# TensorE does the fifth slot step ahead of the last sequence's output projection, while the other engines keep their order

## The diff under test

TensorE walks a list of its own, in which `("s", 4, 0)`, the fifth slot step, stands behind `("scale", 7, 1)` and ahead of the four `("proj", 7, t)`. The scale tasks have no TensorE part. VectorE, ScalarE and GpSimd walk `TAIL` as before, with the fifth slot step behind the projection and its statistics (`norm`). No instruction is added or removed.

```diff
--- before.py
+++ after.py
@@ -252,7 +252,7 @@
             for task in self.at1[u, t]:
                 self.tensor1_task(e, w, *task)
         self.tensor1_values(e, w, *before)
-        for kind, unit, index in TAIL:
+        for kind, unit, index in TAIL_PE:
             if kind == "s":
                 self.tensor2_slot(e, w, unit)
             else:
@@ -774,6 +774,8 @@
         ("proj", 7, 0), ("proj", 7, 1), ("proj", 7, 2), ("proj", 7, 3), ("norm", 7, 0), ("s", 4, 0), ("apply", 7, 0), ("s", 5, 0), ("turn0", 7, 0), ("turn1", 7, 0),
         ("s", 6, 0), ("s", 7, 0), ("s", 8, 0), ("s", 9, 0)]
 
+TAIL_PE = TAIL[:11] + [("s", 4, 0)] + [task for task in TAIL[11:] if task != ("s", 4, 0)]
+
 FIRST_QUERIES, EXPERT_QUERIES = 3, 14
```

## The computation

```python
# first attention, 16 heads of width 16, per sequence
out = jnp.einsum('bhnm,bhmd->bhnd', attn, enhanced_v)
out = out.transpose(0, 2, 1, 3).reshape(Bx, Nx, Cx)
return out @ Wproj + bproj
...
x = _layernorm(x + _L0_attn_ref(x, ...), axis=-1)
# first feed-forward: 16 slot queries attend to the 512 tokens of each sequence
q = jnp.broadcast_to(slot_query, (Bx, NS, D))
o = q + _mha(q, x, x, d_Wq, d_bq, d_Wk, d_bk, d_Wv, d_bv, d_Wo, d_bo)
# then one expert per slot: u, g = silu(h @ W1 + b1), silu(h @ Wg + bg); y = (u * g) @ W2 + b2
# then the tokens attend to the slots, residual, layer norm; then the second block
```

## Where the time went without the edit

| what | value |
|---|---|
| median of 3 runs | 2345.55 us |
| all runs | 2345.80, 2345.55, 2341.17 us |
| span of the profiled execution | 2341.6 us |
| TensorE busy | 2246.9 us, 96% |
| VectorE busy | 1636.6 us, 70% |
| ScalarE busy | 1254.6 us, 54% |
| mean granted TensorE clock | 0.987 |
| span 580 to 590 us: TensorE busy, granted clock | 1.57 us, 0.78 |
| span 590 to 600 us: TensorE busy, granted clock | 10.00 us, 0.87 |

### Profiler output for the unedited kernel

The page is one execution under the profiler, slowest core; times in us unless marked ns, Lnnn a source line. Parts: engine busy times, 40 slices in busy tenths (PEclk is TensorE's granted clock), DMA queues, the critical chain, the costliest instruction groups (busy, mean ns, idle before and its releaser), DMA issues.

```text
span 2341.6 us, 42494 instructions
## 1 busy us (share of the span) xinstructions
PE 2246.9 (96%) x16306; PEld 1318.2 (56%) x16306; DVE 1636.6 (70%) x4252; ACT 1254.6 (54%) x2823; POOL 731.8 (31%) x730
## 2 busy tenths in 40 slices
PE   7999999998898999989899999999999999999998
PEld 3333333333633867666566666666666666666665
DVE  6788888896511845668776677677767777787763
ACT  4666666665221622247666656655655666566640
POOL 3343323321020411244433333333333333333321
PEclk7999999999998999999999999999999999999999
DMA  7454334335288020000000000000001000000001
GB/s 239 152 156 126 111 118 121 113 91 183 79 364 355 2 91 19 28 19 22 6 6 6 3 4 6 6 1 33 15 6 53 6 15 23 20 6 24 21 23 40
DMA packets 68617, 158.44 MB, mean 68 GB/s; under 512 B 6256, under 2 KB 49120, under 8 KB 63936
## 3 DMA queue, kind: packets, MB, share of 16 engines
q1 hardware_dynamic: 65856, 146.55, 17.8%
q0 software_dynamic: 2560, 9.18, 1.7%
HBM read 116.39 MB, written 35.13 MB: 65 GB/s over the span
## 4 chain that ended last, share of the span: by engine, by line
PE 74%; DVE 13%; DMA 4%; ACT 4%; issue 3%; POOL 2%; SPq 0%; POOLq 0%; DVEq 0%; ACTq 0%
PE banks L2057 10%; PE banks L2035 7%; PE banks L1916 6%; PE banks L1930 5%; PE banks L232 4%; PE banks L272 4%; PE banks L245 4%; PE banks L2017 3%; PE banks L1960 3%; PE banks L1975 3%; PE banks L1439 2%; DVE arena L481 2%; PE banks L1942 2%; PE banks L298 2%; DMA arena<-in_e_Wg 2%
## 5 line engine op out<-in xcount | busy, mean ns | idle before, releaser
L481 DVE TENSOR_REDUCE arena<-banks 128x1 f32<-128x512 f32 x512 | 322.8, 682 | 61.1 <-PE banks L232 60.2
L393 ACT ACTIVATE arena<-banks 128x512 f32<-128x512 f32 x512 | 280.3, 596 | 137.3 <-PE banks L245 134.9
L2057 PE MATMUL banks<-arena 128*128 128x512 f32 x640 | 293.2, 595 | 1.0 <-DVE arena L2242 1.0
L2139 ACT ACTIVATE arena<-arena 128x256 f32<-128x256 f32 (+1 forms) x512 | 286.6, 563 | 5.0 <-DVE arena L2248 4.5
L2395 POOL TENSOR_TENSOR arena<-arena 128x512 f32<-128x512 f32 x128 | 162.8, 1272 | 379.9 <-DVE arena L2279 379.9
L1916 PE MATMUL banks<-arena 128*128 128x512 f32 x512 | 241.6, 594 | 2.8 <-DVE arena L2279 2.8
L232 PE MATMUL banks<-arena 96*128 96x512 bf16 x512 | 203.1, 400 | 12.4 <-DVE arena L481 8.9
L245 PE MATMUL banks<-arena 128*128 128x512 bf16 x512 | 193.2, 383 | 2.9 <-ACT arena L393 2.2
L2391 POOL TENSOR_TENSOR arena<-arena 128x16 f32<-128x16 f32 x64 | 189.4, 2959 | 5.4
L2111 ACT ACTIVATE arena<-arena 128x256 f32<-128x256 f32 (+1 forms) x256 | 102.1, 472 | 162.9 <-DVE arena L2224 162.9
L2057 PEld LDWEIGHTS banks<-arena 128*128 128x128 f32 x640 | 115.7, 190 | 126.5 <-issue 116.3
(11 more groups left out here) (304 smaller groups left out, 4231.8 us busy)
## 6 DMA issues: line engine op xcount, KB each, us to landing
arena<-in_e_W SPq DMA_DIRECT2D x16, 2048.0 KB, 15.7
arena<-stacks SPq DMA_DIRECT2D x64, 384.0 KB, 4.7
arena<-in_e_Wg SPq DMA_DIRECT2D x8, 2048.0 KB, 17.6
stacks<-arena SPq DMA_DIRECT2D x32, 384.0 KB, 2.5
stacks<-arena SPq DMA_DIRECT2D x32, 256.0 KB, 2.9
arena<-dens POOLq DMA_DIRECT2D x32, 256.0 KB, 4.8
arena<-in_xT SPq DMA_DIRECT2D x8, 512.0 KB, 8.6
stacks<-arena SPq DMA_DIRECT2D x32, 128.0 KB, 2.7
```

Source lines behind the costliest of these rows:

```text
L393: e.activation(ex[:, j], self.psum[:, self.exp_bank1(k)], ACT.Exp).then_inc(s["a_e"], 1)
L481: e.tensor_reduce(split(self.maxima[n % 2][:, 0:16], TILES, UNIT)[:, t, j:j + 1], self.psum[:, k % 3], AX.X, ALU.max, negate=True).then_in ...
L2057: i = e.matmul(bank, weights[:, c], self.hT[:, c], start=c == 0, stop=c == 1)
L2139: k = e.activation(pr[:, h, at:], pr[:, h, at:], ACT.Exp, bias=mx[:, h:h + 1], scale=rn[:, h:h + 1], accum_out=den[:, h:h + 1])
```

## Expected

The prediction took a chain over DMA and VectorE as the bound, with TensorE idle 8.43 us until sequence 7 was scaled. Base 2345.55 us less 5.1 us saved gave about 2340.4 us, range 2337.0 to 2344.5.

## Timing with the edit

The kernel needs nearly the same time, 0.31% less.

The changed kernel took 2337.28 us (median of 14 runs, 2335.13 to 2343.29) beside 2343.34 us for the kernel before (14 runs). The ratio is 0.9969, with a 95% interval of 0.9960 to 0.9977: faster by 0.31%, that is 5.4 to 9.4 us. The two medians differ by 6.06 us, the two profiled spans by 5.0 us (2341.6 and 2336.6). The quotient of the two medians is 0.9974, so the ratio puts the gain some 1.2 us above their difference.

The account below looks back on a forecast made before the run.

Parts of the forecast that it names:

- The base of the sum: Whole kernel: 2345.55 us as the time before the change, from which the saving of 5.1 us was taken.
- The saving of 5.1 us: Sixth slot step: first transposes at 598.8 instead of 603.96 us, TensorE about 5.1 us ahead, 3.7 if the projection stays slow.
- The clock term: Projection without the gap: clock stays high, matmuls faster than 5.23 us, VectorE's additions and statistics end about 1.4 us earlier.
- The projection starts when it did: Projection of sequence 7: the moved fifth step ends at 588.8 us, ahead of 589.40, so the start is not delayed.
- The 4.2 us of VectorE's chain: Fifth slot step behind the projection: VectorE's first addition to the end of its first normalisation takes about 4.2 us.
- short waits: TensorE before and inside the sixth slot step: short waits expected while about 5.1 us ahead; no size given.
- The lead reached the end: After the sixth step: TensorE bounds the next steps and its progress releases expert weights' DMA, so the lead should last.
- The way to a slower kernel: Fifth step at reduced clock in the gap delays projection and VectorE's chain; ends near 2348.5 us; slower by over 0.2%: 0.03.

## Looking back

### Why the prediction was right about the mechanism and off in the size

The main cause of the measured outcome: before, TensorE stood idle for 6.8 to 8.4 us until VectorE had scaled the last sequence, and then ran the projection behind it at the low clock for 1.6 to 2.8 us more than it needs. The change puts 7.8 us of ready work into that wait, the fifth slot step on TensorE. Not all of it is won, since VectorE does its own part of that step only behind the projection and keeps TensorE waiting once more, for 2.0 us and then 0.3 or 1.4 us. Over two traces of the changed kernel and three of the one before, the stretch from the fourth slot step's product to the last turn shrank from a mean of 32.3 us to 26.5 us, by 5.7 us; with the wait filled by useless matmuls instead it shrank by 2.1 us. Whole kernels ran at 0.9969 (0.9960 to 0.9977) in one comparison and 0.9975 (0.9963 to 0.9987) in another.

Point by point:

- **The base of the sum, 2345.55 us, was too high.** This is the step that failed and spoiled the forecast time. It was the median of three runs, which lay 4.6 us apart; 14 runs of the same kernel had a median of 2343.34 us and 35 others 2343.25. The forecast, 2340.4 us, was therefore only 2.9 us under the 2343.34 us that the kernel before took, where the medians differ by 6.1 us. The time measured, 2337.28 us, lies at the very edge of the range of 2337.0 to 2344.5.
- **The saving of 5.1 us was a little small.** The mean lead in the stretch is 5.7 us, in the first pair of traces 5.9 us. That it came this near is in part luck: against the two further traces of the kernel before, the changed kernel starts the projection 0.8 us later, where the forecast had no delay, and the clock's share is 1.1 to 1.4 us larger than forecast, so the two errors offset each other.
- **The clock term, 1.4 us, was sized from one trace and too small.** The projection's 16 matmuls took 5.07 us up to the next work in that trace and 6.00 and 6.28 us in two more, against 3.45 us at the high clock, so the term is 1.6 to 2.8 us. With the gap filled by useless matmuls and nothing moved, it was won alone: the projection took 3.45 us and the stretch 2.1 us less. That is 2.1 of 5.7 us, so most of the gain in the stretch is the moved work and not the clock; the time of that kernel, a ratio of 0.9993 (0.9980 to 1.0005), is too coarse to show either. The Trainium skill, TensorE: Matmul & The Clock Gate, section "What's actually happening", says that the default state is throttled and that activity releases it, with 1.2 and 2.4 GHz as the two states; the traces agree, with a granted 0.50 behind the gap and 1 where the gap was filled.
- **"The projection starts when it did" held to within 0.8 us.** Counted from the start of the fourth step's product it started at 12.04 us in the first trace of before, at 11.22 us in both of the changed kernel. Two further traces of the kernel before had it at 10.39 us. The order of the program does not explain this; the moment at which the inverse denominators land varies: of the 1.65 us between the first two traces of before, 0.64 us lie in the issue and the rest in the transfer, which took 8.63, 7.62 and 7.37 us in the three traces from GpSimd's first issue to VectorE's first scaling. In the two further traces most of the earlier start was lost again, as more of the projection ran at the low clock. In the changed kernel the fifth slot step sets the start instead (11.22 us in both traces, with the scaling at 6.58 and 6.32 us), and a landing earlier than these brings nothing.
- **The 4.2 us of VectorE's chain, and that it keeps part of the gap, was right.** From the first addition to the transposes it released, it was 4.13 us (592.73 to 596.86). Leaving the product of the fifth step, 3.45 us of TensorE's work, behind the projection made the stretch only 1.1 us longer; letting VectorE and ScalarE do the step early as well made it 1.6 us shorter.
- **The "short waits" were not free.** TensorE waited 2.02 us, and in one of two traces the granted clock fell to half behind that wait, which cost 0.4 us; in the other it stayed at 1. The prediction had no term for this.
- **The lead reached the end, with noise of its own.** From the last turn to the first large product of the token attention (L1002 in the first kernel) it was 158.8, 157.9 and 157.9 us in the traces of before, 160.7 and 157.9 us in those of the changed kernel. The 160.7 us hold a wait of 3.06 us for expert weights, but the third trace of before holds one of 2.94 us at the same matmuls and took 157.9 us all the same. What differs is the granted clock: behind the wait it was 0.50 from 742 to 744 us and again from 752 to 754 us in the first trace of the changed kernel, and 1.00 all through in the third of before. The 32 matmuls behind the wait took 3.25 and 1.93 us. So no loss in the weight stream is seen, and it is mostly this slow clock in one trace that leaves the first pair's spans only 5.0 us apart.
- **The way to a slower kernel did not come.** It had the fifth step at a reduced clock in the gap, delaying the projection. The step ran at the high clock throughout (granted 1.00 from 580 to 590 us), with no idle time ahead of it.

What stays open is why the ratio of the first comparison, 7.3 us at its centre, is above the 5.7 us of the traces; its interval of 5.4 to 9.4 us holds them, and so does the second one, 3.0 to 8.7 us. The difference of the medians, 6.1 us, is closer.

### What to carry to other kernels

Where the chain that ends a wait runs over DMA and another engine, give the idle in-order engine any later work whose inputs are ready, and count the gain as the wait minus what the other engines, still in the old order, put back behind it. Letting those engines do the work early too shortened the stretch by a further 1.6 us here, which the whole time did not show. Price a TensorE gap as its idle time plus the slow matmuls behind it, from more than one trace. For a change of a quarter of a per cent, take the base from many runs: here three runs put it 2.2 us too high, which was nearly half of the saving.

### What the runs showed of the hardware

An earlier end of a wait did not bring an equally earlier end of the work behind it: with the landing 1.65 us earlier, the stretch was only 0.45 to 0.73 us shorter, since the 16 matmuls of the projection then took 6.16 and 6.45 us instead of 5.23 at a clock that rose no sooner.

The same wait of 2.02 us, behind the same work, was followed by a granted clock of 0.58 in one trace of the changed kernel and of 1.00 in the other. Further on, waits of 3.06 and 2.94 us at the same matmuls were followed by 0.50 in one trace and 1.00 in another. Behind a wait of 2.80 us, with the fifth step's product left behind the projection, the clock was still 1.00 when the matmuls set in again at 593.43 us and fell only after 594 us: 0.92 from 594 to 595 and 0.50 from 595 to 598 us.

The four transfers of the inverse denominators, 1 MB together, took 7.3 to 8.6 us from the first issue to their first use over the seven traces in which VectorE waited for them. The Trainium skill, DMA: Bandwidth & Descriptors, section "Latency and other measured facts", gives the access latency of HBM as 0.2 us on average and 2 us at high load. The spread of 1.3 us seen here is smaller than the difference of these two, and no run here shows that this is its cause.
